# Narrower value products, earlier key blocks, and combine rows that come by DMA, in a four-layer gated attention and expert kernel

### What is the reference?

```python
# x: 16 sequences x 64 tokens x 128 features (T = 1024 tokens), 16 heads of 8 features, float32
def reference(x, ctx, mask, g_xattn, g_ffn, ...):
    x = x + tanh(g_xattn[0]) * attention_rope_masked(layernorm(x), ctx, ctx)      # L0
    x = x + tanh(g_ffn[0])   * experts_top2_of_8(layernorm(x))                    # ffn 0: silu(gate) * up, down
    x = x + tanh(g_xattn[1]) * attention_masked(layernorm(x), ctx, ctx)           # L1
    x = x + tanh(g_ffn[1])   * (self_attention(x_n) + moe_one_matrix_top2(x_n))   # L1_ffn, x_n = layernorm(x)
    x = x + tanh(g_xattn[2]) * attention_plain(layernorm(x), ctx, ctx)            # L2
    x = x + tanh(g_ffn[2])   * experts_choose_tokens_16(layernorm(x))             # ffn 1
    x = x + tanh(g_xattn[3]) * one_head_attention(layernorm(x), ctx)              # L3
    x_n = layernorm(x)
    x = x + tanh(g_ffn[3])   * (x_n + moe_swiglu_top2_of_8(rmsnorm(x_n)))         # ffn 2
    return x

def experts(t, weights):             # the form of ffn 0 and ffn 2
    for e in range(8):
        out += combine[:, e] * (act(t @ w_gate[e], t @ w_up[e]) @ w_down[e])   # combine is 0 but for the two best
```

### What does the change do?

- `values`: each product takes only those 64 of the 128 columns of the weight (heads of one parity) that its output partitions keep; PSUM holds 64 columns for a sequence instead of 128, and `value_source` reads them.
- `first_keys`: POOL makes the first three key blocks of the second attention right after the first expert layer's splits; keys and queries have semaphores of their own.
- `normed_x_added` stands behind the last split of the last expert layer.
- For f = 0 and f = 2 row 0 comes from DRAM like the others; the eight products and the two copies go; the store of the rows and its PE transpose stand one unit sooner, and rows count from 0 in `wait_for_weights`.
- ACT splits the third expert's weight one unit sooner in f = 0 and f = 2.

```diff
--- before.py
+++ after.py
@@ -205,8 +205,10 @@
 
     count = 0
     for g in range(f):
-        slots = 2 if g == 1 else 4
-        count += sum(1 for n in range(1, FFN_DENSE[g]) if n % slots == row)
+        if g == 1:
+            count += sum(1 for n in range(1, FFN_DENSE[g]) if n % 2 == row)
+        else:
+            count += sum(1 for n in range(FFN_DENSE[g]) if n % 4 == row)
     return count
 
 
@@ -377,7 +379,8 @@
         v_psum, v_ready = sem("v_psum"), sem("v_ready")
         mv_ready, rstd_ready, xn_ready = sem("mv_ready"), sem("rstd_ready"), sem("xn_ready")
         xT_psum, xT_ready = sem("xT_psum"), sem("xT_ready")
-        blocks_ready, scores_done, max_ready = (sem(n) for n in ("blocks_ready", "scores_done", "max_ready"))
+        blocks_ready, scores_done, max_ready = (sem(n) for n in ("query_blocks_ready", "scores_done", "max_ready"))
+        keys_ready = sem("key_blocks_ready")
         raw_ready, high_ready, signs_ready = sem("raw_max_ready"), sem("max_high_ready"), sem("signs_ready")
         maxT_psum, maxT_ready, shifted_psum = (sem(n) for n in (
             "row_max_transposed", "max_rows_ready", "shifted_scores_psum"))
@@ -428,13 +431,13 @@
             slot, half = k // 2, k % 2
             if c > 0:
                 return
-            if isinstance(e, int) and e == 0 and slot == 0:
-                eng.wait_ge(row_ready, 2 * f + half + 1)
+            if f == 1 and e == 0 and slot == 0:
+                eng.wait_ge(row_ready, half + 1)
             elif half == 0 and f == 1:
                 eng.wait_ge(comb_loaded[slot], 16 * (rows_before(f, slot) + (1 + e if slot else e)))
             elif half == 0:
                 n = 2 * e + slot
-                eng.wait_ge(comb_loaded[n % 4], 16 * (rows_before(f, n % 4) + n // 4 + (1 if n % 4 else 0)))
+                eng.wait_ge(comb_loaded[n % 4], 16 * (rows_before(f, n % 4) + n // 4 + 1))
 
         def xT_bank(m, t):
 
@@ -473,7 +476,7 @@
             return dst[:, :, :, p2 * DK:(p2 + 1) * DK]
 
         def value_source(b, p2):
-            return bank[b][p2 * S:(p2 + 1) * S, :].rearrange("p (n i j c) -> p n i j c", i=2, j=2, c=DK)[:, :, p2, :, :]
+            return bank[b][p2 * S:(p2 + 1) * S, 0:HALF // 2].rearrange("p (n j c) -> p n j c", j=2, c=DK)
 
         def tok(ap, p=P):
             return ap.rearrange("b s d -> (b s) d").rearrange("(t p) d -> p t d", p=p)
@@ -566,6 +569,8 @@
                 if f == 0:
                     load_up(4, 0)
                 sp.wait_ge(comb_stored, 16 * (f + 1))
+                if f != 1:
+                    spread(0, 0)
                 spread(1, 1)
 
                 if f == 0:
@@ -656,8 +661,9 @@
                         pe.wait_ge(v_ready, n - 1)
                     for i in range(4):
                         b = 4 * g + i
-                        for rows in (slice(0, S), slice(S, P)):
-                            last = mm(bank[banks[n % 2]][rows, i * P:(i + 1) * P], src[:, b * S:(b + 1) * S], w)
+                        for p2 in range(2):
+                            heads = w.rearrange("p (n i c) -> p n i c", i=2, c=2 * DK)[:, :, p2, :]
+                            last = mm(bank[banks[n % 2]][p2 * S:(p2 + 1) * S, i * S:(i + 1) * S], src[:, b * S:(b + 1) * S], heads)
                     last.then_inc(v_psum, 1)
                     vcount[0] += 1
 
@@ -719,7 +725,8 @@
                         if m == 2 and g - begin == 2:
                             pe.wait_ge(be_added, 1)
                         keep_warm((6, 3)[g - begin - 1], 3 if m == 2 and g - begin == 1 else 6)
-                    pe.wait_ge(blocks_ready, 2 * g + 2)
+                    pe.wait_ge(keys_ready, g + 1)
+                    pe.wait_ge(blocks_ready, g + 1)
                     after(pe, raw_ready, 2 * g)
                     if g == 0:
                         pe.wait_ge(v_ready, 2)
@@ -848,23 +855,15 @@
                 if t == NT - 1 or i == 1 and t == 3:
                     last.then_inc(logit_psum, 1)
 
-            def first_row(f):
-
-
-                if f == 1:
-                    pe.wait_ge(rsel_ready, 1)
-                else:
-                    pe.wait_ge(comb_ready, (1, 0, 4)[f])
+            def first_row():
+
+
+                pe.wait_ge(rsel_ready, 1)
                 for half in range(2):
-                    if half == 1 and f != 1:
-                        pe.wait_ge(tiles_ready, (1, 0, 2)[f])
                     for i in range(4):
                         t = 4 * half + i
-                        dst = bank[6 + half][:, i * P:(i + 1) * P]
-                        if f == 1:
-                            last = mm(dst, const[:, C_ID + t:C_ID + t + 1].broadcast_to([P, P]), rsel[:, :, :])
-                        else:
-                            last = mm(dst, comb[:, 0, t:t + 1].broadcast_to([P, P]), ident)
+                        last = mm(bank[6 + half][:, i * P:(i + 1) * P], const[:, C_ID + t:C_ID + t + 1].broadcast_to([P, P]),
+                                  rsel[:, :, :])
                     last.then_inc(row_psum, 1)
 
             def combine_tiles(i):
@@ -955,7 +954,10 @@
                 def sums_begun():
 
 
-                    pe.wait_ge(row_ready, 2 * f + 2)
+                    if f == 1:
+                        pe.wait_ge(row_ready, 2)
+                    else:
+                        pe.wait_ge(tiles_ready, (1, 0, 2)[f])
                     if f == 2:
                         pe.wait_ge(combT_ready, 2)
                     for half in range(2):
@@ -1148,9 +1150,8 @@
                 if n == 1:
                     pe.wait_ge(k1_ready, 2)
                     values(wT[:, 7, :], ctxT, (0, 1))
-                if n == 3:
+                if n == 2:
                     combine_tiles(1)
-                    first_row(0)
                 if n == 6:
                     values(wT[:, 7, :], ctxT, (2, 3))
             ffn(0, states[0], values_and_weights)
@@ -1219,7 +1220,7 @@
             def choice(n):
                 if n == 6:
                     choice_places()
-                    first_row(1)
+                    first_row()
                     choice_weights()
                 if n == 7:
                     gather(0, 0)
@@ -1267,9 +1268,8 @@
             def weights_and_biases(n):
                 if n == 0:
                     pe.wait_ge(logits_read, 4)
-                if n == 3:
+                if n == 2:
                     combine_tiles(3)
-                    first_row(2)
                 if n == 4:
                     combine_transposed(3)
             ffn(2, states[2], weights_and_biases)
@@ -1448,9 +1448,9 @@
                             act.activation(over[:, u, :], bank[2 * u + 1][:, :], ACT.Relu, scale=-1.0,
                                            bias=b1_slot[:, slot, 1, c:c + 1]).then_inc(over_ready, 1)
                         if first:
-                            if j == 3 * chunks:
+                            between(j)
+                            if j == 3 * chunks - (f != 1):
                                 split_up(f, 1, 0)
-                            between(j)
                         elif ej == SPLIT_UP_AT[f] and not (last and slot):
                             split_up(f, e + slot, 1 - slot)
 
@@ -1460,9 +1460,9 @@
                 act.wait_ge(dve_to_act, k)
                 act.activation(e_logits[:, tiles, :], e_logits[:, tiles, :], ACT.Exp).then_inc(act_to_dve, 1)
 
-            def row_halves(f):
+            def row_halves():
                 for half in range(2):
-                    act.wait_ge(row_psum, 2 * f + half + 1)
+                    act.wait_ge(row_psum, half + 1)
                     act.copy(comb_row[:, 0, half * HALF:(half + 1) * HALF], bank[6 + half][:, :]).then_inc(row_ready, 1)
 
             def tiles_copied(i):
@@ -1503,9 +1503,8 @@
             exp_of_logits(1)
 
             def rows_0(j):
-                if j == 3:
+                if j == 2:
                     tiles_copied(1)
-                    row_halves(0)
             ffn(0, states[0], rows_0)
             first_half_normed(2, x_norm, rstd)
             xT_halves(2)
@@ -1565,7 +1564,7 @@
                 if j == 6:
                     act.wait_ge(sel_psum, 1)
                     act.copy(sel_tok, bank[4][:, 0:P]).then_inc(sel_copied, 1)
-                    row_halves(1)
+                    row_halves()
                     act.wait_ge(weight_psum, 1)
                     act.copy(weight_tok, bank[5][:, 0:P]).then_inc(weight_copied, 1)
                 if j == 7:
@@ -1614,7 +1613,6 @@
             def rows_2(j):
                 if j == 1:
                     tiles_copied(2)
-                    row_halves(2)
                 if j == 4:
                     combT_halves(2, (4, 5))
             ffn(2, states[2], rows_2)
@@ -1659,6 +1657,23 @@
                         pool.wait_ge(rstd_ready, NT * n + 4)
                         pool.tensor_tensor(shift[:, ts], minus_mean[:, ts], dst[:, ts], ALU.mult).then_inc(shift_ready, 1)
 
```

(31 more changed lines are left out.)

### Where does the old version spend its time?

How to read it: one execution, slowest core, us unless ns; L and a number is a source line. 1 busy time by engine, 2 the same in 40 slices (tenths; PEclk the granted TensorE clock), 3 DMA queues, 4 the chain that set the end, 5 groups by cost and what they waited for, 6 DMA issues and landing times.

```text
span 501.9 us, 14537 instructions
## 1 busy us (share of the span) xinstructions
PE 465.1 (93%) x5976; PEld 350.5 (70%) x5991; DVE 326.6 (65%) x756; ACT 232.2 (46%) x537; POOL 164.5 (33%) x263
## 2 busy tenths in 40 slices
PE   8999899998998999999878999999997888999976
PEld 3667567884775466777646877877875456898966
DVE  6887456664674888888527855544532675787855
ACT  1436653303456322767655334444433356556531
POOL 4446511315463403888520212222211210211920
PEclk9999999999999999999889999999999999999989
DMA  8990005430000000000100212211102101043211
GB/s 283 325 169 5 23 1 161 138 117 19 5 3 3 2 0 3 4 5 3 44 1 1 89 38 65 65 56 50 46 24 86 42 2 44 24 142 121 69 38 54
DMA packets 29186, 29.71 MB, mean 59 GB/s; under 512 B 2224, under 2 KB 25280, under 8 KB 29120
## 3 DMA queue, kind: packets, MB, share of 16 engines
q1 hardware_dynamic: 27952, 27.18, 18.6%
q10 hardware_dynamic: 1168, 1.60, 1.0%
HBM read 28.17 MB, written 0.59 MB: 57 GB/s over the span
## 4 chain that ended last, share of the span: by engine, by line
PE 73%; POOL 7%; issue 7%; DVE 6%; ACT 5%; DMA 0%; POOLq 0%; ACTq 0%; DVEq 0%
PE psum L614 70%; POOL w_up_lo L1724 1%; POOL rstd_slot L1710 1%; POOL x_tok L1756 1%; PE psum L751 1%; DVE stats L1857 1%; PE psum L1089 1%; DVE x_norm L1867 1%; PE psum L623 1%; POOL shift_slot L1712 1%; POOL x_tok L1695 1%; DVE x_tok L2068 1%; DMA w_dn<-in_L_ffn_down_proj 0%; PE psum L831 0%; ACT act_out L1445 0%
## 5 line engine op out<-in xcount | busy, mean ns | idle before, releaser
L1724 POOL TENSOR_TENSOR w_up_lo<-w_up,w_up_hi 128x512 fp32r<-128x512 f32 (+1 forms) x32 | 38.7, 1212 | 201.9 <-ACT w_up_hi L1399 126.3
L614 PEld LDWEIGHTS psum<-w_dn,hid 128*32 128x32 f32 (+1 forms) x1344 | 80.3, 138 | 12.2 <-issue 7.1
L614 PE MATMUL psum<-w_dn,hid 128*32 128x128 f32 (+1 forms) x1344 | 85.5, 276 | 3.1 <-issue 1.8
L614 PE MATMUL psum<-xT_hi,w_up_lo 128*128 128x512 f32 x136 | 60.5, 445 | 7.5 <-POOL w_up_lo L1724 3.2
L1879 DVE TENSOR_REDUCE raw_max<-psum 128x8 f32<-128x512 f32 x64 | 41.2, 686 | 21.1 <-PE psum L614 20.9
L614 PE MATMUL psum<-xT_lo,w_up_hi 128*128 128x512 f32 x136 | 54.1, 398 | 0.0
L614 PE MATMUL psum<-xT_hi,w_up_hi 128*128 128x512 f32 x136 | 54.0, 397 | 0.0
L1376 ACT ACTIVATE probsT<-psum 128x1024 f32<-128x1024 f32 x32 | 32.8, 1025 | 43.4 <-PE psum L614 43.3
L2140 DVE TENSOR_TENSOR hid<-act_out,psum 128x512 f32<-128x512 f32 x28 | 19.3, 688 | 37.2 <-ACT act_out L1548 37.1
L1673 POOL TENSOR_TENSOR k_blk<-kT,const 128x512 f32<-128x512 f32 x24 | 25.0, 1041 | 50.1 <-PE psum L614 38.2
L614 PE MATMUL psum<-zero_bf 128*128 128x512 bf16 x140 | 37.8, 405 | 1.7 <-POOL zero_bf L1632 0.9
(11 more groups left out here) (234 smaller groups left out, 963.2 us busy)
## 6 DMA issues: line engine op xcount, KB each, us to landing
comb_row<-combine SPq DMA_DIRECT2D x15, 512.0 KB, 4.2
v_blk<-in_value_zeros SPq DMA_DIRECT2D x2, 2048.0 KB, 17.8
w_up<-in_L_ffn_w SPq DMA_DIRECT2D x32, 128.0 KB, 2.3
w_dn<-in_L_ffn_w SPq DMA_DIRECT2D x16, 128.0 KB, 2.2
w_up<-in_L_ffn_mlp_w SPq DMA_DIRECT2D x8, 256.0 KB, 2.7
hid<-in_ctx SPq DMA_DIRECT2D x2, 512.0 KB, 15.9
w_up<-in_L_ffn_gate_up_proj SPq DMA_DIRECT2D x8, 128.0 KB, 2.6
w_dn<-in_L_ffn_mlp_w SPq DMA_DIRECT2D x8, 128.0 KB, 2.2
```

The costliest lines, as they stand in the source:

```text
L614: return nc.tensor.matmul(o, l, r, start=start, stop=stop)
L1724: pool.tensor_tensor(w_up_lo[:, slot, 0:m], w_up[:, slot, 0:m], w_up_hi[:, slot, 0:m].bitcast(F32), ALU.subtract).then_inc(w_lo_ready[f], 1)
```

### How fast was the old version?

| what | value |
|---|---|
| median of 3 runs (lowest, highest) | 503.69 us (501.24, 507.57) |
| the profiled execution's own time | 503.73 us |
| its span | 501.9 us |
| granted clock of TensorE | 0.989 |
| busy: PE, PEld, DVE, ACT, POOL | 93%, 70%, 65%, 46%, 33% |
| chain that ended last: PE, POOL, issue, DVE, ACT | 73%, 7%, 7%, 6%, 5% |
| one `k_blk` on POOL (L1673, x24) | 1041 ns |
| one `q_blk` on POOL (L1680, x24) | 617 ns |

### What was predicted before the run?

PE was taken to bound the kernel (93% busy, 73% of the chain). Terms 3.3 + 2.8 + 1.6 + 2.6 + 0.6 = 10.9 us take 503.7 to about 493; predicted 493.0 us, range 489.5 to 498.0.

### Did it help?

The edit saved 2.8% of the run time.

| what | before | after |
|---|---|---|
| median (lowest, highest), beside each other on one chip | 503.99 us (501.24, 507.57) | 490.1 us (489.29, 490.73) |
| ratio, 95% interval | | 0.9719 (0.9656 to 0.9783) |
| the profiled execution's own time, its span | 503.73 us, 501.9 us | 490.73 us, 488.9 us |
| granted clock of TensorE in the profile | 0.989 | 0.997 |

What follows compares the result with a forecast made beforehand.

Steps and rivals of the forecast that it cites:

- The wait for the last split: Ahead of the last expert, PE idles 2.77 us for a split POOL began only behind x's intake; moving the intake gains 2.8 us.
- The opening of the last expert layer: First row's products (1.95 us) and PE's idle time for ACT (1.94 us) go, 0.6 us stays: about 3.3 us gained.
- The row in the first expert layer: The row's products take 2.35 us there; DVE's products and copies give back some, so 1.6 us is gained.
- Value products of 64 columns for 128: Each of six groups of sixteen value products gets 0.83 us shorter; with partial hiding, 2.6 of 5.0 us counted.
- Early key blocks: At the second attention's start a 1.04 us step goes, but warming products precede the first scores: 0.6 us gained.
- The other side: Strongest way to a slower kernel: both rows land late, DVE stops, openings lose, strided value products get no shorter: 505 us.

### Why was the prediction right?

It forecast 493.0 us, with a range of 489.5 to 498.0 us; the kernel takes 490.1 us. The direction and the order of size were right, and the gain was 13.9 us for a forecast of 10.7. How near it came is in part luck: terms that were too small and too large partly cancel, and some of the gain is clock that no term of the change accounts for. The fastest executions of the two kernels, 501.06 us at a mean granted clock of 0.996 and 489.29 us at 1.000, lie 11.8 us apart. The main cause of the measured outcome is the place of POOL's intake of the normed x into the residual, behind the last split of a weight instead of ahead of it, 4.5 us of the gain: moved alone in the kernel before, it took the last expert layer's stage from 77.82 to 73.31 us and the kernel from 503.9 to 498.7 us; put back alone in the changed kernel, it brought 77.80 us again and the kernel from 490.1 to 494.2 us. The next is the row made by PE, 3.2 us at the last layer's opening. The forecast had these two the other way round. Point by point:

- **The wait for the last split, forecast 2.8 us, measured 4.5 us.** Ahead of the last expert of the last layer PE waited for the last part of a weight, which POOL began only behind its intake of x. This term was mis-sized, and it is the largest miss. The wait of 2.77 us was read rightly and went. What the sum left out is TensorE's clock behind it: in the profile before, the granted clock fell to 0.50, the 1.2 GHz level, within two microseconds of PE's start, which cost some 1.7 us more. With the intake put back ahead of the split the fall came back in the same place; with the same delay but PE kept busy with twelve warming products it stayed at 1.00, and the stage took 76.23 us instead of 77.80, in one profile of each. So it is PE's own idleness that draws the clock down here, and this wait cost more than it lasted. The page TensorE: Matmul & The Clock Gate of the Trainium skill, in Part 1 on the clock gate, says that an activity monitor sets the gate by how busy PE has been recently; these traces agree, with 0.50 behind the idle wait and 1.00 behind the filled one.
- **The opening of the last expert layer, forecast 3.3 us, measured 3.2 us.** PE made expert 0's row of combine weights there and ACT copied it, while PE waited for ACT; now the row comes by DMA. The row's products (1.95 us) and most of PE's wait for ACT (1.94 us, now 0.55) went; the stage fell from 6.89 to 3.72 us and rose to 6.89 when the row alone was given back to PE. A fall of the clock can follow this wait too, and does not each time: with the row back the clock fell to 0.50 behind the wait in one profile, but in the profiles of before and of the intake moved alone, with the same wait, it stayed at 1.00.
- **The row in the first expert layer, forecast 1.6 us by itself, measured about 0.8 us over the layer, and only together with the earlier split of the third expert's weight.** The layer's stage, up to its sum, fell from 42.07 and 41.93 us (before, and with the intake alone moved) to 40.23, 39.81 and 39.68 us (three kernels with the change there), 2.1 us by the means, of which 1.3 us are the value products. At the seventh unit the 1.6 us were there (11.00 us behind the router's ranks before, 9.44 after); some was given back at the layer's end, where PE now waits 0.46 us for the last down weight. The forecast also put all of it down to the row's products. With the row by PE again the stage was 0.8 to 1.3 us longer. With the third split alone put back one unit later, PE waited 1.85 us for that split and the stage was 1.0 to 1.6 us longer. The row and the split lie in series on one path: when the first goes, the second becomes what PE waits for, so undoing either loses as much as the pair gained, or more. The rows' way by DMA cost what was forecast, within a microsecond: DVE waited once, 0.9 us.
- **Value products of 64 columns for 128, forecast 2.6 us, measured about 2.9 us, but in other stages.** The size was right (1.97 us to 1.15 us for sixteen), the split of it was wrong. The forecast held one of the six groups of sixteen products to be hidden, the first in the first expert layer, and took 2.6 us of the other five. Of the opening's two groups it counted 0.8 us and none came: PE works 1.63 us less there and then waits for DVE's normed x, so that the transposes start 5.14 us behind the values in both forms. Beside the second layer's expert sums 1.0 us was counted because DVE looked as busy as PE; all 1.63 us came (64.10 to 62.47 us). In the first expert layer products of 128 columns alone cost 1.3 us (41.18 us for a mean of 39.91), more than the 0.83 us of the one group that was not held to be hidden.
- **Early key blocks, forecast 0.6 us, measured 0.27 us** (15.55 to 15.28 us). POOL makes the first three key blocks of the second attention ahead of time. As the forecast had it, warming products stand in front of the first scores: in the profile before they end 0.2 us before the scores begin, so little of POOL's 1.04 us could show. No run undid this part alone; the stage has nothing else of the change in it.
- **The other side, rows that come late from DRAM and strided weight columns that save nothing,** did not come: the DMA rows landed in 3.6 to 5.7 us, and strided weight columns ran at the pace of 64.

The measured terms, 4.5, 3.2, 0.8, 2.9 and 0.3, sum to 11.7 us, and the two profiled spans differ by 13.0. Most of the rest is clock: the stage with the third and fourth attentions took 63.65 us in the profile before, with a fall in it, and 62.21 us after, and this fall came and went from kernel to kernel (63.80 us with the row by PE, 63.76 with wide value products, 62.20 to 62.34 in the others), with nothing changed inside the stage; its cause stays open. Two executions at a granted clock of 1.000 leave this out: 496.24 us with the intake alone moved and 489.29 us with everything, so that the rest of the change is worth 7.0 us at full clock, by one execution of each; the terms without the intake sum to 7.2.

### What carries over to other kernels?

Price a wait of TensorE by the time it lasts and then look at the granted clock in short windows behind it: if it falls, the wait is worth more. Here removing the wait got the clock's share back, and so did filling it with products that compute nothing. When two things stand in series on a path (here the row's products and the split behind them), count their gain once and move both; undoing one at a time shows more loss in sum (here 1.1 and 1.4 us by the means) than the pair gained (0.8 us). Work taken off the busiest engine ahead of a wait for another engine's result only makes the wait longer, as in the opening here: check for the next wait behind it before counting it.

### What did the runs show of the hardware?

- TensorE's granted clock fell to 0.50 for about three microseconds, starting between one and two microseconds after the end of a wait of 2.75 us (intake ahead in the changed kernel) and 2.77 us (before), and not at all in that place with PE busy in the wait. Behind a wait of 1.9 us (PE for ACT, the last layer's opening with the row by PE) it fell in one profile of three.
- A float32 product of 128 weight rows, 64 output partitions and 64 moving columns, in pairs on the two halves of the output partitions, has a pace of about 28 ns for each of its two instructions, where 128 moving columns had 55 ns (1.15 us and 1.97 us for 32, less some 0.27 us for the first, over 31). The moving columns are taken in runs of 16 features, two neighbouring heads, that begin every 32 features (so each half of the output partitions takes every other pair of heads); contiguous columns, 16 instructions in 0.69 us, have the same 28 ns.
- The executions of one kernel spread with the clock: the 13 runs of before lay between 501.06 and 507.05 us with a granted clock of 0.996 down to 0.979, and the four of after between 489.29 and 490.73 us with one of 1.000 down to 0.996.
